# The last eight token tiles of a mixture of experts go through their two chosen experts instead of all eight

### What is the reference?

```python
logits = xf @ gate_W.T
pi = _sinkhorn(-logits)                  # 20 iterations over 2048 x 8
_, top_idx = jax.lax.top_k(pi, 2)
g = jnp.einsum('nd,efd->enf', xf, W_gate)
u = jnp.einsum('nd,efd->enf', xf, W_up)
y = jnp.einsum('enf,edf->end', silu(g) * u, W_down)
out = jnp.zeros_like(xf)
for k in range(2):
    out = out + y[top_idx[:, k], n_ar] * pi[:, k:k + 1]
# then: x = x + layernorm(out)
```

### What was edited?

Chunks 0 and 1 stay as they are. For tiles 8 to 15, every token gives two rows (one for each chosen expert) of 130 numbers: the normalised token, the index of its destination, and its weight. Two new steps find each row's place in an order sorted by expert, in which every expert begins a new slot of 256 rows; 15 slots are the most that can be needed, and all 15 are computed. GpSimd scatters the rows into DRAM with 16 indirect DMAs, eight plain DMAs read them back sorted, and TensorE transposes them. Each slot is two units; a unit is two hidden blocks of 256 rows (gate and up in one bank each) and a down product of 128 rows. `slot_down` runs four units behind `unit_up`, all downs share bank 4, and ScalarE evicts each with the row's weight as its scale (`unit_output`). Thirty indirect DMAs send the outputs to DRAM in token order; two plain DMAs read them back, and the pairs are added, normalised and stored. The remainder `a_lo` of the units is made by VectorE instead of GpSimd.

```diff
+DENSE = 2
+DT = 8
+ST = NT - DT
+SLOT = 2 * P
+NSLOT = (2 * ST * P + NX * (SLOT - 1)) // SLOT
+UNITS, RT = 2 * NSLOT, 2 * NSLOT
+GROUPS = [range(a, min(a + TPC, RT)) for a in range(0, RT, TPC)]
+ROW = E + 2
+NOWHERE = 1000000.0
+POS_AT = 1
+SCATTER_AT = [4 + i * 24 // (2 * ST) for i in range(2 * ST)]
+DOWN_LAG, OUTPUT_LAG = 4, 5
+ROWS_AT = (8, 12)
...
+            sp.wait_ge(scattered, 16 * 2 * ST)
+            for i, group in enumerate(GROUPS):
+                sp.dma_start(xs[:, group.start:group.stop, :], slot_rows[:, group.start:group.stop, :]).then_inc(xs_in[i], 16)
+            store(DENSE - 1)
...
+            sp.wait_ge(ys_out, 16 * RT)
+            pairs = token_rows.rearrange("(p t k) d -> p t k d", t=ST, k=2)
+            for i, ts in enumerate(halves):
+                sp.dma_start(yt[:, ts, :, :], pairs[:, ts, :, :]).then_inc(yt_in[i], 16)
+            for i in range(2):
+                store_half(i)
...
+            def scatter_tokens(i):
+                t, k = divmod(i, 2)
+                if i == 0:
+                    pool.wait_ge(filled, 16)
+                    pool.wait_ge(rows_ready, 2)
+                    pool.wait_ge(tables_ready, 6)
+                    pool.wait_ge(place_ready, 1)
+                nc.gpsimd.indirect_dma_start(sorted_rows, bass.IndirectOffsetOnAxis(place_i[:, k, t:t + 1], 0),
+                                             rows[:, k, t, :], None).then_inc(scattered, 16)
+            def scatter_outputs(n):
+                if n % TPC == 0:
+                    pool.wait_ge(xs_to_ready, n // TPC + 1)
+                pool.wait_ge(ys_ready, n + 1)
+                nc.gpsimd.indirect_dma_start(token_rows, bass.IndirectOffsetOnAxis(xs_to[:, n:n + 1], 0),
+                                             ys[:, n, :], None, bounds_check=2 * ST * P - 1, oob_is_err=False).then_inc(ys_out, 16)
...
+            def unit_silu(u):
+                act.wait_ge(gu_done, DENSE * HID + u + 1)
+                nc.scalar.activation(sg[:, u % 3, :], unit_banks(u)[0][:, :], ACT.Silu, scale=1.0 / WSCALE).then_inc(sg_ready, 1)
+            def unit_hi(u):
+                act.wait_ge(y_done, DENSE * NX + (u - 8) // 2 * 2 + 2 if u >= 8 else DENSE * NX - 1 + u // 4)
+                act.wait_ge(a32_ready, DENSE * HID + u + 1)
+                nc.scalar.activation(unit_hidden(a_hi, u), a32[:, u % ARING, :], ACT.Copy).then_inc(a_hi_ready, 1)
+            def unit_output(k):
+                act.wait_ge(y_done, DENSE * NX + k + 1)
+                nc.scalar.activation(ys[:, k, :], bank[4][:, 0:E], ACT.Copy, scale=xs[:, k, E + 1:E + 2]).then_inc(ys_ready, 1)
+            high_columns(0)
+            high_columns(1)
+            for u in range(UNITS):
+                unit_silu(u)
+                if u:
+                    unit_hi(u - 1)
+                if u % 4 == 0 and u and u // 4 + 1 < len(GROUPS):
+                    high_columns(u // 4 + 1)
+                if u >= OUTPUT_LAG:
+                    unit_output(u - OUTPUT_LAG)
+                if u == 5:
+                    norm_guess(DENSE - 1)
+            unit_hi(UNITS - 1)
+            for k in range(UNITS - OUTPUT_LAG, UNITS):
+                unit_output(k)
...
+            def positions():
+                dve.wait_ge(tables_ready, 6)
+                dve.wait_ge(position_done, 1)
+                link(nc.vector.tensor_reduce(counts[:, :], position_ps[:, ST * NX:2 * ST * NX].rearrange("p (t e) -> p e t", e=NX), axis=AX.X, op=ALU.add))
...
+                nc.vector.tensor_copy(place_i[:, :, :], place[:, :, :]).then_inc(place_ready, 1)
...
+            for u in range(UNITS):
+                unit_product(u)
+                if u:
+                    unit_lo(u - 1)
+                if u % 4 == 0 and u and u // 4 + 1 < len(GROUPS):
+                    low_columns(u // 4 + 1)
+                if u == 2:
+                    output_statistics(DENSE - 1)
+                if u == 8:
+                    normalise(DENSE - 1)
+            unit_lo(UNITS - 1)
...
+            for i, ts in enumerate(halves):
+                dve.wait_ge(yt_in[i], 16)
+                flink(nc.vector.tensor_tensor(fin[:, ts, :], yt[:, ts, 0, :], yt[:, ts, 1, :], ALU.add))
+                for t in range(ts.start, ts.stop):
+                    last = nc.vector.bn_stats(fst[:, t, :], fin[:, t, :])
+            flink(last)
+            mean_and_variance(nc, flink, fst, fmean, fvar, fscratch).then_inc(fvar_ready, 1)
+            dve.wait_ge(frstd0_ready, 1)
...
+            for c in range(1, DENSE):
                 for n in range(HID):
+                    if c == DENSE - 1 and n == POS_AT + 1:
+                        token_positions()
+                        pe.wait_ge(place_ready, 1)
                     up(c, n, False)
...
+            def unit_up(u, weights):
+                if u % 4 == 0:
+                    pe.wait_ge(xT_ready, u // 4 + 1)
+                if u == 2:
+                    pe.wait_ge(xT_ready, 2)
+                before = DENSE * HID + u - 3 if u >= 3 else max(m for m in range(DENSE * HID) if m % HID % 3 == u)
+                pe.wait_ge(a32_ready, before + 1)
+                ts = slice(u // 2 % 2 * SLOT, (u // 2 % 2 + 1) * SLOT)
+                x_hi, x_lo = (a[:, u // 4 % 2, ts] for a in (xT_hi, xT_lo))
+                for dst, hi, lo in zip(unit_banks(u), (keep["wgT_hi"], keep["wuT_hi"]), (keep["wgT_lo"], keep["wuT_lo"])):
+                    for jj in range(2):
+                        part = dst[:, jj * SLOT:(jj + 1) * SLOT]
+                        w_hi, w_lo = (w[:, bass.ds(weights + (u % 2 * 2 + jj), 1), :].rearrange("p a f -> p (a f)") for w in (hi, lo))
+                        nc.tensor.matmul(part, w_hi, x_hi, start=True, stop=False)
+                        nc.tensor.matmul(part, w_hi, x_lo, start=False, stop=False)
+                        last = nc.tensor.matmul(part, w_lo, x_hi, start=False, stop=True)
+                last.then_inc(gu_done, 1)
+            def slot_down(k, weights):
+                s, half = divmod(k, 2)
+                pe.wait_ge(a_lo_ready, DENSE * HID + 2 * s + 2)
+                if k:
+                    pe.wait_ge(ys_ready, k)
+                else:
+                    pe.wait_ge(weigh_done, DENSE * NX)
+                y = bank[4][:, 0:E]
+                for j in range(FT):
+                    w_hi, w_lo = (keep[w][:, bass.ds(weights + j, 1), :].rearrange("p a d -> p (a d)") for w in ("wdT_hi", "wdT_lo"))
+                    rows_of = slice(j % 2 * SLOT + half * P, j % 2 * SLOT + (half + 1) * P)
+                    h_hi, h_lo = (unit_hidden(a, 2 * s + j // 2)[:, rows_of] for a in (a_hi, a_lo))
+                    nc.tensor.matmul(y, h_hi, w_hi, start=(j == 0), stop=False)
+                    nc.tensor.matmul(y, h_lo, w_hi, start=False, stop=False)
+                    last = nc.tensor.matmul(y, h_hi, w_lo, start=False, stop=(j == FT - 1))
+                last.then_inc(y_done, 1)
+            transposes(0)
+            transposes(1)
+            down(DENSE - 1, NX - 1, False)
+            pe.wait_ge(slot_weights_ready, 1)
+            weights = []
+            for u in range(UNITS):
+                if u % 2 == 0:
+                    weights.append(pe.value_load(slot_weights[0:1, u // 2:u // 2 + 1], min_val=0, max_val=(NX - 1) * FT))
+                unit_up(u, weights[u // 2])
+                if u % 4 == 0 and u and u // 4 + 1 < len(GROUPS):
+                    transposes(u // 4 + 1)
+                if u >= DOWN_LAG:
+                    slot_down(u - DOWN_LAG, weights[(u - DOWN_LAG) // 2])
+            for k in range(UNITS - DOWN_LAG, UNITS):
+                slot_down(k, weights[k // 2])
```

More of the change, by code:

```diff
@@ L826, in experts @@
     rank = sb("rank", [P, NX])
-    key, hot, tmp = (sb(n, [P, NT, NX]) for n in ("key", "hot", "tmp"))
+    key, tmp = (sb(n, [P, NT, NX]) for n in ("key", "tmp"))
+    hots = sb("hots", [P, 2, NT, NX])
+    tri, thresholds, earlier, slots = sb("tri", [P, P]), sb("thresholds", [P, NX]), sb("earlier", [P, NX, NX]), sb("slots", [P, NSLOT])
+    both, position = sb("both", [P, ST, NX]), sb("position", [P, ST, NX])
+    counts, tiles, base = (sb(n, [P, NX]) for n in ("counts", "tiles", "base"))
+    grid, slot_grid = sb("grid", [P, NX, NX]), sb("slot_grid", [P, NSLOT, NX])
+    slot_expert, slot_weights = sb("slot_expert", [P, NSLOT]), sb("slot_weights", [P, NSLOT], I32)
+    place, place_i = sb("place", [P, 2, ST]), sb("place_i", [P, 2, ST], I32)
+    rows, fill = sb("rows", [P, 2, ST, ROW]), sb("fill", [P, ROW])
+    xs, xs_to = sb("xs", [P, RT, ROW]), sb("xs_to", [P, RT], I32)
+    xT_hi, xT_lo = sb("xT_hi", [P, 2, BANK], F16), sb("xT_lo", [P, 2, BANK], F16)
+    ys = att_buf[:, 0:RT * E].rearrange("p (n d) -> p n d", d=E)
     coef = sb("coef", [P, NT, NX])
@@ L831, in experts @@
     y_late = sb("y_late", [P, LATE, BANK])
+    yt = y_late[:, 0:ST // 2, :].rearrange("p a (t k d) -> p (a t) k d", k=2, d=E)
```

(146 more changed lines are left out.)

86 lines of the change are left out of this document (64 added, 22 removed).

### Where does the old version spend its time?

One profiled execution on the slowest core, in us unless ns is written; L12 is line 12 of the kernel. 1 busy time (PEld: TensorE's weight loads), 2 busy tenths in 40 slices (PEclk: granted clock), 3 DMA queues, 4 the chain that ended last, 5 costly groups with the idle time before them and its releaser, 6 DMA issues. The chain is left out here.

```text
span 1481.1 us, 23556 instructions
## 1 busy us (share of the span) xinstructions
PE 1412.3 (95%) x8781; PEld 662.1 (45%) x8781; DVE 1193.6 (81%) x2192; ACT 1046.6 (71%) x1202; POOL 1038.8 (70%) x542
## 2 busy tenths in 40 slices
PE   6899999999999999999999999999999399899997
PEld 3433444444444444444444444444444266465664
DVE  5788888888888888888888888888877768756464
ACT  5777777777777877777777778777767354556564
POOL 2955979788897979797888979797700034555554
PEclk9999999999999999999999999999999789999999
DMA  1030322222130303222222303032021000000000
GB/s 41 1 72 18 77 43 44 43 44 51 43 72 15 72 16 78 40 47 43 44 55 39 72 15 72 15 78 72 15 65 57 1 1 1 1 9 7 0 7 8
DMA packets 29218, 55.34 MB, mean 37 GB/s; under 512 B 12984, under 2 KB 13760, under 8 KB 25536
## 3 DMA queue, kind: packets, MB, share of 16 engines
q0 software_dynamic: 4032, 29.36, 9.6%
q1 hardware_dynamic: 25088, 24.68, 7.1%
HBM read 23.50 MB, written 1.17 MB: 17 GB/s over the span
## 5 line engine op out<-in xcount | busy, mean ns | idle before, releaser
L777 DVE TENSOR_TENSOR probs<-score_pv_ps,shift 128x512 f32<-128x512 f32 x1024 | 664.9, 686 | 150.9 <-PE score_pv_ps L624 150.8
L732 ACT ACTIVATE probs<-probs,cb_all 128x1024 f32<-128x1024 f32 x512 | 587.8, 1148 | 177.2 <-DVE probs L777 173.9
L622 PE MATMUL score_pv_ps<-q_hi,kc_hi 128*128 128x512 f16 x1024 | 389.5, 380 | 1.7 <-DVE probs L777 0.9
L623 PE MATMUL score_pv_ps<-q_lo,kc_hi 128*128 128x512 f16 x1024 | 388.1, 379 | 0.0
L624 PE MATMUL score_pv_ps<-q_hi,kc_lo 128*128 128x512 f16 x1024 | 388.1, 379 | 0.0
L695 ACT ACTIVATE dif_abs<-max_ps 128x1024 f32<-128x1024 f32 x248 | 252.0, 1016 | 83.2 <-PE max_ps L580 80.4
L760 DVE CUSTOM_DVE_ANT_0 dif_abs<-max_ps,dif_abs 128x1024 f32<-128x1024 f32 x248 | 301.1, 1214 | 0.2 <-ACT dif_abs L695 0.2
L897 POOL TENSOR_TENSOR a_lo<-a,a_hi 128x512 f16<-128x512 f32 x128 | 148.1, 1163 | 124.8 <-ACT a_hi L960 117.8
L516 POOL TENSOR_TENSOR wdT_lo<-probs,wdT_hi 128x2048 f16<-128x2048 f32 x51 | 209.1, 4100 | 4.3
L516 POOL TENSOR_TENSOR wuT_lo<-probs,wuT_hi 128x2048 f16<-128x2048 f32 x50 | 205.1, 4101 | 4.2
L622 PEld LDWEIGHTS score_pv_ps<-q_hi,kc_hi 128*128 128x128 f16 x1024 | 99.6, 97 | 175.1 <-issue 45.8
(11 more groups left out here) (205 smaller groups left out, 1683.6 us busy)
## 6 DMA issues: line engine op xcount, KB each, us to landing
kc_scratch<-kc_scratch POOLq DMA_DIRECT2D x28, 1024.0 KB, 7.4
shift<-shift_rows SPq DMA_DIRECT2D x60, 256.0 KB, 3.8
kc_scratch<-L_ffn_W_down SPq DMA_DIRECT2D x2, 1024.0 KB, 5.3
x<-L_attn_query SPq DMA_DIRECT2D x4, 256.0 KB, 3.8
out<-x SPq DMA_DIRECT2D x4, 256.0 KB, 2.4
shift_rows<-negmax SPq DMA_DIRECT2D x60, 2.0 KB, 1.4
taps_all<-L_attn_conv_w SPq DMA_DIRECT2D x8, 3.0 KB, 2.2
w_raw<-L_attn_Wq SPq DMA_DIRECT2D x1, 64.0 KB
```

Of the source, the lines that this page charges most:

```text
L622: nc.tensor.matmul(dst, kc_hi[:, h % 3, ks], q_hi[:, qs], start=True, stop=False)
L623: nc.tensor.matmul(dst, kc_hi[:, h % 3, ks], q_lo[:, qs], start=False, stop=False)
L732: nc.scalar.activation(two, two, ACT.Exp, bias=cb_all[:, 0, h:h + 1], scale=1.0 / SQD).then_inc(exp_done, 1)
L777: nc.vector.tensor_tensor(probs[:, (h * NT + kt) % PRING, c, :], score_bank(h, s), shift[:, par, c, :], ALU.add).then_inc(sub_done, 1)
```

### How fast was the old version?

| | before |
|---|---|
| median of 3 runs | 1483.08 us (1482.76 to 1484.8) |
| the profiled execution's own time | 1482.9 us |
| its span | 1481.1 us |
| TensorE busy, share of the span | 1412.3 us, 95% |
| VectorE busy | 1193.6 us, 81% |
| ScalarE busy | 1046.6 us, 71% |
| GpSimd busy | 1038.8 us, 70% |
| mean granted TensorE clock | 0.987 of full speed |

### What happened to the run time?

The kernel now needs 0.93% more time.

| | before | after |
|---|---|---|
| median | 1483.08 us (1480.94 to 1484.8, 5 runs) | 1497.13 us (1492.96 to 1499.08, 5 runs) |
| ratio after to before | | 1.0093, interval 1.0075 to 1.0111 |
| span of the profiled execution | 1481.1 us | 1495.4 us |
| TensorE busy | 1412.3 us | 1372.7 us |

A forecast was written before the change was run, and what follows sets the result against it. It took the TensorE-ScalarE round trip per unit to bound the new stage: begin at 1358 us, stage 112 (91 + 10 + 5 + 6) to 1470, tail 23, span 1493, time 1495 us; range 1468 to 1525.

The forecast's parts named there:

- round trip between TensorE and ScalarE: New stage: each down waits for the previous down's eviction, queued behind the newest silu; 3.65 us a unit, not back to back.
- The size of a unit: New stage: up 1.3, hand-over 0.2, silu and rounding about 0.5 each, eviction 0.3, hand-over back 0.2, down 0.67: 3.65 us.
- the up products and the hand-over: Start of each new unit: twelve 256-column products 1.3 us, then 0.2 us until ScalarE's silu.
- transposes and their roundings: New stage, beside the units: transposes, roundings and a table load add 6 us.
- the five early units: Beginning of the new stage: five early units take 10 us together.
- the four downs behind the last unit: End of the new stage: four draining units take 5 us together.
- The clock was held to stay full: TensorE in the new stage: clock holds at 1.00; a fall to half would cost up to 50 us more.
- The start: Ahead of the new stage: place-finding stalls 5 us, extra VectorE/GpSimd work 4, sorted rows 3; begins 1358, not 1346.
- TensorE's queue has no gaps: The two replaced dense chunks: TensorE sets the pace without gaps; 16 times 7.88 us makes 126 us.
- The tail: After the last product: scatter, two reads, then statistics, norm and store; 23 us where it was 9 before.
- last scatter: First term of the tail, after the last product: 4 to 5 us.
- statistics, norm and store: Last term of the tail, after the two reads: 11 us.

### Why was the prediction right?

What was predicted was 1495 us, slower by 12; measured were 1497.13 us, slower by 14. The mechanism that it named for the slow units is the one that the runs show. Several sizes were off, and that the sum came so close is partly luck. Its pieces, one by one:

- **The main cause: a round trip between TensorE and ScalarE in every unit.** Predicted: each down product of the new stage waits for the eviction of the down before it, and ScalarE issues that eviction only behind the silu of the unit that TensorE has just finished, so TensorE's 1.97 us of work becomes 3.65 us. Measured: 4.05 us for one unit and 4.13 on average of four, with TensorE standing still 1.6 us of it. With nothing changed but the eviction issued ahead of the silu, a unit took 2.12 us and the kernel 1444.9 us, 38 us faster than before the change; with it between silu and rounding, 3.50 us a unit and 1475.0 us. With 27 us of further products put into the wait, 25 units took 104.0 us against 106.2 (103 without the stretches at a low clock), and the time did not rise (1493.6 against 1496.4 us). The loss is this order of one queue.
- **The size of a unit was too small by 0.4 us (4.05 against 3.65), 8 to 10 us over 25 units.** The terms for the up products and the hand-over (1.5), the silu (0.5) and the rounding (0.5) were right. From the eviction's start to the down it is 0.59 us where 0.5 was estimated, and from the down to the next unit's first product 0.93 where 0.67 was taken. What was left out is that weights addressed by a register slow the restart and the down. With the expert a constant these two are 0.50 and 0.67, and a unit takes 3.69 us, near the predicted 3.65; on average of four it is 3.82 against 4.13, so the register costs 0.3 us a unit. The other terms of the stage moved too: transposes and their roundings came to about 4 us and not 6, the five early units took 8.0 us and not 10, and the four downs behind the last unit 8.1 us and not 5. With the clock's share the stage took 123 us where 112 was forecast.
- **The clock was held to stay full; that step missed in part.** It rested on one stretch of four microseconds before the change. It fell towards half for about two units at places that differed between two profiles (0.62 and 0.52 of full speed from 1412 to 1420 us; 0.78 and 0.80 from 1376 to 1384, 0.68 and 0.90 from 1428 to 1436), and to half, 1.2 GHz, for the last downs, each 2.0 us apart where 1.2 was forecast. By these records that cost about 6 us (2.3 in the stage, 0.9 in the last unit, 2.6 in the drain), a share that no run isolates: with the waits filled the clock was full in the one profile taken, but the intervals of the two kernels' times overlap.
- **The start.** Predicted: the first unit starts at 1358 us, 12 us late. It started at 1354.2, but 13.2 us behind its dense counterpart: the dense stage replaced took 131 us, not 126. The step that failed is that TensorE's queue has no gaps in the dense chunks. Four times it waits 0.9 us for VectorE's product `a`, and once in the drain for GpSimd's remainder; each such place puts the products behind it back by about 1.07 us, 5.4 us in all. Two of the five in the timeline of the kernel before:

```profile
1358.87 0.39 PE L1252 MATMUL ebank<-h_hi,wgT_hi 128*128 x1 [0.91 <-DVE a L1109]
...
1469.29 0.23 PE L1271 MATMUL ebank<-wdT_hi,a_hi 128*128 128x128 f16 x1 [0.88 <-POOL a_lo L897]
```

  Of the 13.2 us, 0.9 were there already when the expert products began. Up to the down that follows the place search the delay grows by 7.1 us (the place search, the added choice steps, and the clock at 0.57 and 0.66 of full speed in two windows of four microseconds, where it was full before), over the next three downs by 3.4 more, and waiting for sorted rows and the first transposes add 1.5 (the remaining 0.3 is spread). GpSimd's 16 scatters of sorted rows take about 1 us each, yet the delay stands at 11.4 to 11.7 us from 1315 to 1347 while most of them run: they fit into its idle time.
- **The tail.** Predicted 23 us from the last product, measured 18. From the last product to the reads it is 3.3 us, where 4 to 5 was forecast for the last scatter. The first of the two reads of 512 KB is there 3.9 us after it is issued, where 7 was forecast for both. The second takes 4.8 us from its own issue at about 1481.0, and lands while VectorE still works on the first half, so it adds no wait. The timeline:

```profile
1477.33 0.37 ACT L1145 ACTIVATE att_buf<-ebank,xs 128x128 f32<-128x128 f32 x1 [1.62 <-PE ebank L1628]
...
1478.47 0.98 POOL L1015 DMA_INDIRECT token_rows<-att_buf,xs_to  x1 [0.94 <-ACT att_buf L1145]
1480.58 0.81 SPq L959 DMA_DIRECT2D y_late<-token_rows  x2
1484.49 0.69 DVE L1451 TENSOR_TENSOR fin<-y_late 128x512 f32<-128x512 f32 x1 [15.46 <-DMA y_late<-token_rows]
```

The last eviction, a scatter that has landed 2.1 us after its issue, the reads, then 10.9 us of statistics, norm and store, as forecast (11).

So the end is right partly by errors that offset each other: the start was put 4 us too late and the tail 5 us too long, the stage 11 us too short. Set against the 72 us between the dense stage and the new products alone (131 and 59 us), the round trip with its register and clock took 64, the start 13 and the tail 9. That is 86 us against 72, and the kernel is 14 us slower. The idea behind the change is sound: with the eviction first it is 38 us faster than before.

### What carries over to other kernels?

When a buffer has one slot, its release is part of the loop: look where in the releasing engine's queue that instruction stands, and what those ahead of it wait for. Here a 0.36 us eviction stood behind a silu that needs the newest products, and behind the rounding that follows it. That turned 2.1 us of work into 4.1, and moving the eviction two places up in the same queue was worth 52 us, about 47 of them in the units themselves. A second slot in another bank may do the same; no run here tried it. The other columns of the same bank would not serve for that: the Trainium skill, "PSUM — Partial Sum Buffer", section "PSUM bank collisions raise a hardware error", says that two engines may not be in one bank at once in the same partitions, even at different addresses; no run here shows it.

### What did the hardware show that was not expected?

- TensorE's granted clock can fall while its work is spread evenly. After the change, with 63 of 103 us busy and no wait over 2.5 us listed, it fell towards half at one or two places that changed from profile to profile. With further products in the waits (87 of 103 us busy) it did not fall in the stage, in the one profile taken. But with the expert a constant it did not either, with 55 of 95 us busy. Why it fell in one kernel and not in the other stays open.
- Down products whose weights are addressed by a register came 0.23 us per triple right after a wait, and 0.17 with a constant. Where TensorE hardly waited (the eviction first), the register cost nothing on the downs: 0.67 us for twelve products (1388.91 to 1389.58), and 0.1 us more at every fourth unit. That its instructions were then made ready ahead of time is a likely reason that no run isolates.
- An indirect DMA of 128 rows holds GpSimd for 0.98 us in 39 of 46 cases, whether the rows have 520 or 512 bytes (1.5 us at most).
